# Norm tiles turned one at a time, attention context multiplied into the output weights, expert rows in three loads

**Profiler page.** The page is one execution under the profiler, slowest core; times in us unless marked ns, Lnnn a source line. Parts: engine busy times, 40 slices in busy tenths (PEclk is TensorE's granted clock), DMA queues, the critical chain, the costliest instruction groups (busy, mean ns, idle before and its releaser), DMA issues.

```text
span 946.0 us, 13620 instructions
## 1 busy us (share of the span) xinstructions
PE 800.5 (85%) x4211; PEld 589.5 (62%) x4234; DVE 483.5 (51%) x1278; ACT 295.2 (31%) x597; POOL 133.9 (14%) x119
## 2 busy tenths in 40 slices
PE   4867788997999799989998899596899797969990
PEld 3433346786678667755777899366575354659880
DVE  4888873335443634450352222348758994613335
ACT  1565534414341334213012122001049580113220
POOL 4000001010101010114040000410007400410004
PEclk9989999999999999999999999889899797979995
DMA  9900001000300030020215543420002000177612
GB/s 348 354 2 0 0 1 45 1 0 1 134 1 1 5 129 1 1 97 37 89 57 189 194 166 135 134 89 0 1 1 90 1 0 1 51 263 275 213 35 83
DMA packets 31124, 76.23 MB, mean 81 GB/s; under 512 B 2905, under 2 KB 21474, under 8 KB 27106
## 3 DMA queue, kind: packets, MB, share of 16 engines
q1 hardware_dynamic: 29154, 70.34, 20.7%
q0 software_dynamic: 1920, 5.25, 1.7%
HBM read 60.52 MB, written 15.06 MB: 80 GB/s over the span
## 4 chain that ended last, share of the span: by engine, by line
PE 60%; DVE 20%; issue 6%; POOL 6%; DMA 4%; ACT 3%; DVEq 1%; SPq 0%; ACTq 0%; POOLq 0%
PE mps L1313 33%; PE gps L1620 8%; PE gps L1313 6%; PE gps L1384 3%; PE mps L1709 3%; POOL expert_in L493 2%; PE gps L1348 2%; DVE arena L921 2%; DVE graph L878 2%; DVE arena L1185 2%; DMA ff_w<-in_moe_w 1%; PE mps L1319 1%; DVE arena L925 1%; DMA graph<-expert_in 1%; PE mps L1325 1%
## 5 line engine op out<-in xcount | busy, mean ns | idle before, releaser
L1313 PE MATMUL mps<-q_T,ff_w 128*128 128x128 f32 x800 | 100.5, 284 | 10.1 <-issue 9.9
L1313 PEld LDWEIGHTS mps<-q_T,ff_w 128*128 128x128 f32 x800 | 98.2, 199 | 16.0 <-issue 14.7
L1620 PE MATMUL gps<-ff_w,att_T 128*128 128x256 f32 x400 | 95.2, 388 | 0.1
L921 DVE TENSOR_TENSOR arena<-arena 128x640 f32<-128x640 f32 x55 | 52.2, 960 | 75.4 <-ACT arena L613 64.8
L1313 PE MATMUL mps<-normed_T,ff_w 128*128 128x512 f32 (+1 forms) x288 | 82.2, 440 | 5.1 <-DVE normed_T L807 4.1
L1313 PE MATMUL mps<-ff_w,arena 128*128 128x256 f32 x360 | 79.0, 380 | 4.3 <-ACT arena L548 4.3
L1620 PEld LDWEIGHTS gps<-ff_w,att_T 128*128 128x128 f32 x400 | 74.9, 195 | 9.6 <-ACT att_T L711 0.3
L1384 PE MATMUL gps<-graph 128*128 128x512 bf16 (+1 forms) x342 | 64.9, 322 | 15.9 <-DVE graph L878 12.5
L1313 PEld LDWEIGHTS mps<-ff_w,arena 128*128 128x128 f32 x360 | 68.0, 190 | 14.3 <-ACT arena L548 5.3
L711 ACT ACTIVATE att_T<-mps,moe_b 128x128 f32<-128x128 f32 x100 | 33.3, 365 | 125.8 <-PE mps L1313 125.8
L414 POOL TENSOR_SCALAR var_eps<-mv 128x5 f32<-128x5 f32 x14 | 3.8, 270 | 480.3 <-DVE mv L792 476.4
(11 more groups left out here) (309 smaller groups left out, 1216.0 us busy)
## 6 DMA issues: line engine op xcount, KB each, us to landing
ff_w<-in_moe_w SPq DMA_DIRECT2D x16, 1024.0 KB, 7.0
ff_w<-in_moe_w SPq DMA_DIRECT2D x32, 512.0 KB, 4.7
ff_w<-in_ff_w SPq DMA_DIRECT2D x8, 1024.0 KB, 11.2
expert_out<-arena SPq DMA_DIRECT2D x36, 128.0 KB, 1.7
mix_w<-in_mix_w SPq DMA_DIRECT2D x4, 1024.0 KB, 4.9
expert_in<-arena SPq DMA_DIRECT2D x1, 3456.0 KB, 25.4
expert_out<-arena SPq DMA_DIRECT2D x1, 3456.0 KB, 30.2
graph<-expert_in SPq DMA_DIRECT2D x1, 2432.0 KB, 10.1
```

Source lines behind the costliest of these rows:

```text
L921: dve.tensor_tensor(p1[:, i, :], p1[:, i, :], p2(i), ALU.max).then_inc(S["prob2_taken"], 1)
L1313: ins = pe.matmul(out[:, c:c + w], lhsT, rhs[:, c:c + w], start=(n == 0), stop=(n == len(pairs) - 1))
L1620: ins = pe.matmul(gps[:, 512:512 + D], hid_chunk[:, j, :], wd[:, j, :], start=(j == 0), stop=(j == J - 1))
```

**Timings so far.**

| what | before |
|---|---|
| median time (3 runs) | 946.41 us (945.1 to 949.13) |
| the profiled execution: its own time, and its span | 947.81 us, 946.0 us |
| TensorE matmul busy | 800.5 us (85%) |
| VectorE busy | 483.5 us (51%) |
| ScalarE busy | 295.2 us (31%) |
| GpSimd busy | 133.9 us (14%) |
| chain that ended last, by engine | PE 60%, DVE 20%, issue 6%, POOL 6%, DMA 4%, ACT 3% |
| stores of single expert chunks (expert_out) | 36 |
| mean granted TensorE clock | 0.943 |

**Reference program.**

```python
def _linear_attn(x, Wq, Wk, Wv, Wo, bo):
    q = softmax(split(x @ Wq) * scale, axis=-1)
    k = softmax(split(x @ Wk) * scale, axis=-2)
    v = split(x @ Wv)
    context = einsum('bhnd,bhne->bhde', k, v)
    out = einsum('bhnd,bhde->bhne', q, context)
    return out.transpose(0, 2, 1, 3).reshape(b, n, dm) @ Wo + bo

for i in range(4):
    h = _layernorm(x, ln1_g[i], ln1_b[i])
    x = x + _linear_attn(h, Wq[i], Wk[i], Wv[i], Wo[i], bo[i])
    h = _layernorm(x, ln2_g[i], ln2_b[i])
    x = x + (gelu(h @ W1[i] + b1[i]) @ W2[i] + b2[i])
...
for e in range(E):
    y = relu(x @ W1[e].T + b1[e]) @ W2[e].T + b2[e]
    out = out + combine[..., e:e + 1] * y
```

**Patch.** In a norm, each of the five tiles raises the semaphore by itself, TensorE transposes the two blocks of a tile when that tile is there, and both copies are split into columns 0 to 511 and 512 to 639. The products behind a norm begin after the first part and wait for the second only where they need it. One norm, whose source is in PSUM, still waits for all its tiles (whole=True). In the mixer the context is made transposed, multiplied with the output weights (256 columns), scaled by k_inv in the copy, and then multiplied by q_T. Expert rows come in three loads (the first chunk beyond DIRECT alone, the others up to chunk 5, the rest), and ScalarE waits on the semaphores of the three loads itself; SyncE no longer waits for them. One more place gets three idle products (keep_warm) after the transposes.

```diff
+        mix_m = flat(att_T[:])[:, 0:KD * D].rearrange("p (k d) -> p k d", k=KD)
...
+        def row_groups(m):
+            return ((DIRECT[m], DIRECT[m] + 1, "x_next_loaded"), (DIRECT[m] + 1, HEAD, "x_head_loaded"),
+                    (HEAD, chunks_of((E0, E1)[m]), "x_rest_loaded"))
...
+        def turn_parts(b):
+            return ((0, bank(b)[:, 0:512]), (1, bank(b)[:, 512:NP]))
+
+        def part_of(ap, g):
+            return ap[:, 0:512] if g == 0 else ap[:, 512:NP]
...
-                sp.sem_inc(S["x_rows"], DIRECT[m])
+                if m == 0:
+                    for c0, _, name in row_groups(m):
+                        sp.sem_inc(S[name], 16 * (c0 - 1))
                 sp.wait_ge(S["scattered"], 16 * 2 * NT * (m + 1))
-                groups = ((DIRECT[m], HEAD, "x_head_loaded"), (HEAD, chunks_of(experts), "x_rest_loaded"))
-                for c0, c1, name in groups:
+                for c0, c1, name in row_groups(m):
                     sp.dma_start(x_all[m][:, c0 * D:c1 * D].rearrange("p (c d) -> p c d", d=D),
                                  xs[c0 * P:c1 * P].rearrange("(c p) d -> p c d", p=P)).then_inc(S[name], 16)
-                for c0, c1, name in groups:
-                    sp.wait_ge(S[name], 16 * (m + 1))
-                    sp.sem_inc(S["x_rows"], c1 - c0)
...
-                act.wait_ge(S["normT_filled"], 2 * n)
-                if g is None:
-                    ins = act.activation(dst, bank(2), ACT.Copy)
-                else:
-                    ins = act.activation(dst, bank(2), ACT.Identity, bias=b, scale=g)
-                ins.then_inc(S["normT_act"], 1)
+                for half, ps in turn_parts(2):
+                    act.wait_ge(S["normT_filled"], 2 * n - 1 + half)
+                    if g is None:
+                        ins = act.activation(part_of(dst, half), ps, ACT.Copy)
+                    else:
+                        ins = act.activation(part_of(dst, half), ps, ACT.Identity, bias=b, scale=g)
+                    ins.then_inc(S["normT_act"], 1)
...
-                act.activation(att_T[:, 1, :], bank(4), ACT.Copy).then_inc(S["att_act"], 1)
+                act.activation(mix_m[:, 1, :], bank(4, D), ACT.Copy, scale=k_inv[:, 1:2]).then_inc(S["att_act"], 1)
...
-                    act.wait_ge(S["x_rows"], act.snap(rows_no))
-                    act.reg_add(rows_no, rows_no, 1)
-                    act.reg_alu(rows_no, rows_no, rows_before + chunks_of(experts), ALU.min)
+                    for c0, _, name in row_groups(m):
+                        act.reg_alu(needed, row_no, 16 * (c0 - 1), ALU.max)
+                        act.reg_alu(needed, needed, 16 * c0, ALU.min)
+                        if m == 1:
+                            act.reg_add(needed, needed, 16 * (loaded_by_first[name] - c0 + 1))
+                        act.wait_ge(S[name], act.snap(needed))
+                    act.reg_add(row_no, row_no, 16)
                     c = act.snap(at, min_val=0, max_val=(chunks_of(experts) - 1) * D)
                     act.activation(x_chunk, x_all[m][:, bass.ds(c, D)], ACT.Copy).then_inc(S["x_copied"], 1)
...
-                    ins = dve.tensor_scalar(dst[:, i, :], src[:, i, :], mv[:, i, 0:1], rstd[:, i:i + 1],
-                                            ALU.subtract, ALU.mult)
-                return ins
+                    dve.tensor_scalar(dst[:, i, :], src[:, i, :], mv[:, i, 0:1], rstd[:, i:i + 1],
+                                      ALU.subtract, ALU.mult).then_inc(S[ready], 1)
...
-                dve.wait_ge(S["normT_filled"], 2 * turns[0] - 1)
-                if g is None:
-                    ins = dve.tensor_copy(dst, bank(4))
-                else:
-                    ins = dve.tensor_scalar(dst, bank(4), g, b, ALU.mult, ALU.add)
-                ins.then_inc(S["normT_dve"], 1)
+                for half, ps in turn_parts(4):
+                    dve.wait_ge(S["normT_filled"], 2 * turns[0] - 1 + half)
+                    if g is None:
+                        ins = dve.tensor_copy(part_of(dst, half), ps)
+                    else:
+                        ins = dve.tensor_scalar(part_of(dst, half), ps, g, b, ALU.mult, ALU.add)
+                    ins.then_inc(S["normT_dve"], 1)
...
-                    ins = dve.scalar_tensor_tensor(out=context[:, k, 0:P], in0=mps[:, k * 256:k * 256 + P], scalar=k_inv[:, k:k + 1],
-                                                   in1=headmask[:], op0=ALU.mult, op1=ALU.mult)
+                    ins = dve.tensor_tensor(context[:, k, 0:P], mps[:, k * 256:k * 256 + P], headmask[:], ALU.mult)
...
-                dve.tensor_copy(att_T[:, 0, :], bank(2)).then_inc(S["att_dve"], 1)
+                dve.tensor_scalar(mix_m[:, 0, :], bank(2, D), k_inv[:, 0:1], None, ALU.mult).then_inc(S["att_dve"], 1)
                 residual(2 * i + 1, "proj_filled", i, x_mix)
-                link(normalise(x_mix, normed, stats_taken=True))
-                dve.sem_inc(S["norm_ready"], 1)
+                normalise(x_mix, normed, stats_taken=True)
...
-            def product(out, pairs):
+            def product(out, pairs, rest_ready=None):
 
                 ins = None
                 width = out.shape[-1]
                 for c in range(0, width, 512):
                     w = min(512, width - c)
+                    if c and rest_ready:
+                        rest_ready()
                     for n, (lhsT, rhs) in enumerate(pairs):
                         ins = pe.matmul(out[:, c:c + w], lhsT, rhs[:, c:c + w], start=(n == 0), stop=(n == len(pairs) - 1))
...
-            def turn_norm(src, warm=0):
+            def turn_norm(src, warm=0, whole=False):
                 turns[0] += 1
                 n = turns[0]
                 if n > 1:
-                    pe.wait_ge(S["normT_dve"], n - 1)
-                    pe.wait_ge(S["normT_act"], n - 1)
+                    pe.wait_ge(S["normT_dve"], 2 * n - 2)
+                    pe.wait_ge(S["normT_act"], 2 * n - 2)
                 keep_warm(warm)
-                pe.wait_ge(S["norm_ready"], n)
-                turn(src, 0, bank(4)).then_inc(S["normT_filled"], 1)
-                turn(src, 1, bank(2)).then_inc(S["normT_filled"], 1)
+                for i in range(NT):
+                    pe.wait_ge(S["norm_ready"], NT * n if whole else NT * (n - 1) + i + 1)
+                    for k, b in ((0, 4), (1, 2)):
+                        ins = pe.transpose(bank(b)[:, i * P:(i + 1) * P], src[:, i, k * P:(k + 1) * P], ident[:])
+                    if i >= NT - 2:
+                        ins.then_inc(S["normT_filled"], 1)
+
+            def most_turned():
+                pe.wait_ge(S["normT_dve"], 2 * turns[0] - 1)
+                pe.wait_ge(S["normT_act"], 2 * turns[0] - 1)
 
             def norm_turned():
-                pe.wait_ge(S["normT_dve"], turns[0])
-                pe.wait_ge(S["normT_act"], turns[0])
+                pe.wait_ge(S["normT_dve"], 2 * turns[0])
+                pe.wait_ge(S["normT_act"], 2 * turns[0])
...
-            def tokens_by(src, w, c0, filled=None):
-
-                for i in range(NT):
+            def tokens_by(src, w, c0, filled=None, last_ready=None):
+
+                for i in range(NT):
+                    if last_ready and i == NT - 1:
+                        last_ready()
                     ins = product(mps[:, c0 + i * D:c0 + (i + 1) * D], [(part(src, k, i), w[:, k, :]) for k in range(KD)])
...
-                                  [(k_tok[:, j, m * P:(m + 1) * P], v_tok[:, j, m, 0:P]) for j in range(NT)])
+                                  [(v_tok[:, j, m, 0:P], k_tok[:, j, m * P:(m + 1) * P]) for j in range(NT)])
...
-                    product(bank(b), [(context[:, m, 0:P], q_T[:, m, :])]).then_inc(S["att_filled"], 1)
+                    product(bank(b, D), [(context[:, m, 0:P], weight(w, 3)[:, m, :])]).then_inc(S["att_filled"], 1)
...
-                tokens_by(att_T, weight(w, 3), 0, "proj_filled")
+                tokens_by(q_T, mix_m, 0, "proj_filled")
                 if i < GAT:
                     gat_scores(i)
                 turn_norm(normed, warm=6 if i < GAT else 20)
-                norm_turned()
+                most_turned()
                 pe.wait_ge(S["ffw_loaded%d" % (i % 2)], 32 * (i // 2 + 1))
                 srcs, wu = [normed_T[:, k, :] for k in range(KD)], expert_up(FF, i % 2)
-                up(8 * i, 4, srcs, wu)
+                up(8 * i, 4, srcs, wu, rest_ready=norm_turned)
...
             turn_norm(xn_tok, warm=26)
-            norm_turned()
+            keep_warm(3, 0)
+            most_turned()
...
-            turn_norm(normed, warm=8)
-            norm_turned()
+            turn_norm(normed, warm=8, whole=True)
+            most_turned()
```

More of the change, by code:

```diff
@@ L277, in build @@
         ys = nc.dram_tensor("expert_out", ((CHUNKS + 2) * P, D), F32, kind="Internal").ap()
[L280 to L297, removed]
@@ new lines, in build @@
```

(62 more changed lines are left out.)

**Estimate beforehand.** It took time where the change acts as a chain through one engine after another, TensorE and copies awaiting each other. Attention, norms and expert rows sum to 20 us: 946.4 becomes 926, stated as 928 us, range 919 to 937.

**Outcome.** New time over old: 0.9733, so faster.

| what | before | after |
|---|---|---|
| median time, 4 runs each | 946.92 us (945.1 to 949.13) | 922.31 us (918.48 to 926.5) |
| ratio of after to before, 95% interval | | 0.9733 (0.9707 to 0.976) |
| profiled execution: its time, its span | 947.81, 946.0 us | 918.48, 916.8 us |
| mean granted TensorE clock in it | 0.943 | 0.965 |

The kernel is 24.6 us faster by the medians; the forecast of 928 us lies 18.9 us under the same median before. The profiled execution of after is the fastest of its four, so the two profiled executions are 29.3 us apart, 4.7 us more than the medians.

The account below looks back on a forecast made before the run.

Parts of the forecast that it names:

- the norms, put at 8.5 us: In all norms, transposes under the tiles and a shorter first copy: five gain 6.4 us together, seven others 2.1 us.
- five norms of 1.35 us: Layer 0's first, layer 3's second, both expert stages, layer 1's entry: next product starts 1.35 us earlier, 6.4 us together.
- Norms whose tiles are ready: The other seven norms, which find their tiles ready, gain some 0.3 us each, 2.1 us together.
- Attention, put at 6.4 us: Mixer: shorter context products and ScalarE copy save 1.9 us in each of layers 1 to 3, perhaps 0.7 in layer 0.
- Expert rows, put at 5.2 us: Expert stages: earlier one-chunk load without SyncE's counting saves 2.2 us in the first; earlier weight request 3 us in the second.
- The way to a slower time: ScalarE's longer register work reaches TensorE, 1 us in each of 36 chunks: net 962 us; chance of slower 0.03.

**Why the prediction was right, and which term was too small.**

Forecast were 928 us (919 to 937), and faster with a chance of 0.91; the kernel went from 946.9 to 922.3 us. The direction held, and so did the mechanism as far as it went: the steps of the chain between TensorE, VectorE, ScalarE and SyncE grew shorter. The main cause is the norm part, and a share of its worth is TensorE's clock, which the forecast left out: 5.4 us in one stretch of the profiles, 2.7 to 4.3 us by the medians. With the norms alone put back the kernel took 937.5 us, so they are worth 15.2 of the 24.6 us; with the expert rows alone put back it took 929.8 us (7.5), with attention alone 929.2 us (6.9). The three figures sum to 29.6 us, more than the whole. One reason may be that they share a part in layer 0: the graph scores of that mixer layer start at about 141 us in the profiles with either the norms or attention put back, at 136 to 138 us with both changed. That is not shown, as another profile with the norms put back has 138.8 us.

**The step that failed: the norms, put at 8.5 us and worth 15.2 us.** The forecast priced each norm by its waits at full clock. (Its five norms of 1.35 us make 6.75 us, not the 6.4 put down, so by its own rows the term is 8.9 us.)

- Where a norm was counted as holding TensorE up, the price was right in one case of five: in layer 3 the time from the first scaled tile to the next product fell from 4.15 to 2.80 us, 1.35 us as forecast. At the second gate it fell by 1.58 us (5.49 to 3.91, with the transposes at half clock in both), at layer 1's entry by 1.06 us (3.96 to 2.90) and at the first gate by only 0.64 us (3.97 to 3.33). At this gate idle products ahead of the transposes hold TensorE until 454.3 us, 1.4 us behind the start of the tiles (in layer 3 it is 0.5 us), and three more stand between the transposes and the gate. In layer 0 nothing was gained; the product starts even 0.4 us later (6.82 us behind the start of the tiles instead of 6.40). The timeline of the changed kernel shows why: twelve idle products (first line) hold TensorE until 14.5 us, and the tiles are ready at 11.4 us (9.69 and 1.70). So these five gave some 4 to 5 us where 6.4 were put down.

```profile
10.12 4.54 PE L1331 MATMUL mps<-zero_b 128*128 128x512 bf16 x12
...
14.49 1.26 PE L1343 MATMUL mps<-ident,normed 128*128 128x128 f32 x10
```

- Norms whose tiles are ready gained 0.3 us each where this was measured, as forecast: from the start of the graph sum ahead of mixer layer 2 to the first product behind the norm that follows it there were 12.98 us before (285.54 to 298.52) and 12.66 us after (278.07 to 290.73).
- What the forecast lacked is TensorE's granted clock. With the norms as before TensorE stands 4.2 us ahead of the second gate; its granted clock is at 0.50 behind that, 1.2 GHz, and the gate's products take 4.3 us instead of 2.3 us in the changed kernel. Seventeen more idle products there and three at layer 1's entry, with every wait for another engine left as it was, brought that kernel from 937.5 to 933.2 us (2.7 us if each is measured from the kernel before beside it, 4.3 us as it stands), and its gate's products to 2.4 us. From layer 1's entry to the last expert product it then needed 285.2 us, as the changed kernel does (285.0), against 290.6 us. So in these profiles the worth of the norm part in that stretch can be had from the clock alone. The three idle products that the change itself adds at layer 1's entry are not the cause: with only these left out it took 923.1 us, which the times do not tell from 922.3 us. The Trainium skill, page "TensorE: Matmul & The Clock Gate", section "Part 1: The HAM clock gate (the "warmup" mystery)", says that TensorE's clock has two levels, 1.2 and 2.4 GHz, and that activity releases the throttle; the trace agrees, with 0.50 in one kernel and 1.00 in the other at the same products.
- Between layer 0's scores and the first gate the profile with the norms put back is 5.4 us longer: some 0.3 us for each of six norms, the 1.35 and 0.64 us above, and 1.5 us of clock. The 64 products behind layer 3's second norm take 19.1 us there instead of 17.6, and start at a granted clock of 0.50 (421.9 to 424.9). The kernel before took 17.6 us for them too, so that fall is not in every execution.
- The rest, up to 5 us before layer 0's scores, is not settled. The profile of the kernel with the norms put back and extra idle products, which act only later, has 138.8 us there, and the one without these products 141.4 us; 1.5 us of that are twenty products with the output weights that took 4.6 us in the one and 6.1 us in the other. So a part of it differs from one execution to the next.

**Attention, put at 6.4 us, came out at 6.9 us, in part by luck.** (The 95% intervals with attention put back and with all three parts changed overlap a little.) In layers 1 to 3 it was 1.6 us each and not 1.9, as the context products took 1.13 us and the copy 0.47 us, where 0.97 and 0.3 had been put down. In layer 0, put at 0.7 us, the profile with attention put back has the graph scores 3 to 5 us later than those with both changed; 3.0 us of that are the context products (4.11 us at a granted clock of 0.58, where the new ones take 1.13 us), and the rest is open.

**Expert rows, put at 5.2 us, were somewhat small:** by the traces 3.0 us in the first stage (put at 2.2) and 3.5 in the second (put at 3). With all rows up to chunk 5 in one load again, and ScalarE still waiting for itself, the kernel took 924.2 us; by its profile the first stage lost its 3.0 us and the second kept its gain. So the first stage gains by the small first load, with TensorE's wait down from 2.6 to 0.9 us. Part of that is clock again: the sixteen products behind the long wait take 5.4 us at a granted clock of 0.68, behind the short one 3.7 us at 1.00. The Trainium skill, page "Perfetto Trace Analysis", section "DMA Optimizations", says that splitting transfers may let some of the work start sooner; the trace agrees: the expert products start 3.6 us after the rows are asked for (481.43 to 485.01), instead of 5.3 us (484.16 to 489.45) with all rows up to chunk 5 in one load. In the second stage the reason held as told: counted from the second gate, SyncE asks for the fifth expert's weights after 32.7 us, against 42.3 us in the kernel before and 40.2 us with the expert rows alone put back: 7.6 to 9.7 us earlier, where some 10 were forecast. But they were asked for while 2.4 MB of rows were in transfer, and their second half took 8.1 us to land instead of 4.6, so only 3.5 us come of it and TensorE still stands 6.4 us.

**The way to a slower time did not come:** ScalarE's longer register work per chunk stays hidden where it was looked at. From the first to the last of the final eighteen chunk products it was 65.7 us before (851.90 to 917.61) and 65.6 after (822.76 to 888.35).

**What to carry to other kernels.**

Price a wait of TensorE by what follows it as well: where the rows show the granted clock at half behind a wait, shortening the wait also returns the slow products, and idle products alone may return most of it, as in one stretch here. Do not price a few us from one profile of each kernel, as the clock differs between executions. Cut a step that several engines share into tiles only where TensorE waits for it; a step behind work that is there anyway gave 0.3 us or nothing. Keep an engine that issues transfers from waiting for their arrival when a later transfer depends on it.

**What the runs showed of the hardware that was not expected.**

A wait of much the same length brought the clock down in one execution and not in another. Ahead of the fourth expert of the first stage TensorE stood 2.98 us before the change, and the 32 products behind took 5.44 us (granted clock 0.69); after it stood 3.24 us, and they took 3.81 us (1.00). Nor does the clock fall at the same place each time: the changed kernel, and the kernel with the rows up to chunk 5 in one load, do the same up to the first gate. The twenty products with the output weights took 6.15 us in layer 0 and 4.56 us in layer 2 of the first, 4.58 and 6.24 us in the second, with a granted clock of 0.74 and 1.00 against 1.00 and 0.73.

The second half of an expert's weights, 512 KB, asked for while 2.4 MB of rows were in transfer on the same queue, took 8.1 us (809.24 to 817.32); asked for after the rows it took 4.6 us (842.01 to 846.60).
